# Attention with a product-key FFN on one core: three PSUM banks for the row maxima and two for the scores, alternating in TensorE's order

## The chip, the cores and the metric

The kernel runs on one core of a Trainium2 chip. The metric is the device time of one execution in microseconds (us), launch to end. One profiled execution was taken as well; its trace gives start and duration of each instruction, the granted clock of TensorE and the waits.

## What is computed

For each of four sequences of 512 tokens with 128 channels, 16 heads of width 8:

```python
q, k, v = split_heads(x @ Wq), split_heads(x @ Wk), split_heads(x @ Wv)
attn = softmax(einsum('bhqd,bhkd->bhqk', q, k) * e ** -0.5) + bias        # bias from rel_table
out = layernorm(attn @ v, eps=1e-3) * gamma + beta
x = layernorm(x + out)
# FFN: 32 experts, the best 4 per token by a small product of keys
h = x @ hasher_w.T; sim = h @ keys.T; vals, idx = top_k(sim, 4); w = softmax(vals)
out = sum_k w[k] * silu(x @ values_down[idx[k]]) @ values_up[idx[k]]
x = layernorm(x + out * scale)
```

The output has the shape (4, 512, 128) in float32.

## The kernel before

The program is written engine by engine; each engine runs its own list of instructions in order, and semaphores join them. After a preparation the attention runs in **rounds**, one for each sequence t (0 to 3), each of U = 16 **steps** u (four groups of four heads, times four chunks of 128 keys). A fifth round and a tail finish the FFN of the last sequence. The FFN of sequence t-1 and the norms of t-2 are spread as named jobs over the steps of round t (`JOBS`).

In one attention step TensorE has these instructions, for which the text uses short names:

- **S0 to S3** (`scores`, L1014): scores of one head, 128 keys by 512 queries in bfloat16, each a whole PSUM bank of `st_ps`. ScalarE then takes each one's exponential, **E0 to E3** (L645, `probs`).
- **M0 to M3** (`maximum_scores`, L1003): scores the other way round for a head seven steps ahead (`LEAD`), into `sm_ps`. VectorE reduces each to row maxima, **R0 to R3** (L746, `neg_max`). The maxima go back as a shift in the scores: GpSimd splits them (`split_shift`), TensorE turns them (job `shift1` and so on), ScalarE copies them (`shift_rows`), a DMA puts them into `q_stack`.
- **V** (`values`, L1027): the values of the step before, four matrices of 128 by 32 against `probs`, accumulated over four steps in `ov_ps`. V needs E3 of the step before.

What a step u puts between them is decided in `round_` of the TensorE program: the jobs `before` come after M2, the jobs `behind` after M3. Some matter below. `o0` to `o3` turn the finished output of a head group; they need `o_sb`, which ScalarE copies out of `ov_ps` once V has ended its fourth chunk (`o_copy`, L562; in the steps u = 0, 4, 8 and 12). The turn follows in the same step for u = 0, 4 and 8, and at u = 14 for the group that ended at u = 12. `x1t` (u = 5) turns the normed activations, which come out of a long chain over VectorE and GpSimd. `up0` to `up7` are the FFN's second product for the sequence before, `down0` to `down7` its first, `w0` to `w7` spread the expert weights, and `wt` turns them.

ScalarE's order in a step is E0, E1, E2, then `o_copy` if there is one, then the copies for the jobs `before`, then E3, then the copies for the jobs `behind`:

```python
for j in range(J - 1):
    exp(t, u, j)
...
if u and u % C == 0 and attention:
    o_copy(t, u // C - 1, t)
copies(before)
...
    exp(t, u, J - 1)
copies(behind)
```

PSUM has eight banks, all in use: `st_ps` three, `sm_ps` two, `ov_ps`, `mi_ps` and `si_ps` one each. A matmul that writes a bank first waits for the reader of what was there. With `st_ps` rotating over three, a score waits for the exponential three before it (with one exception where a round ends); with `sm_ps` over two, a maximum's matmul waits for the reduction two before it. TensorE's list is strict: what stands behind a waiting matmul waits too.

Of the kernel before, what the change touches and what calls it, by code (L numbers as in the profile page):

```python
# [5 lines left out]
def bass_postln_attention_product_key_ffn(nc, x, w_q, w_k, w_v, rel_table, gamma, beta,  # L6
# [9 lines left out]
    P = 128  # L16
# [30 lines left out]
    with ctx:  # L47
# [172 lines left out]
        def score_bank(k):  # L220


            return 1 if k == U * J - 1 else k % 3

        def scores_since(k):

            return next(n for n in range(1, 5) if score_bank((k - n) % (U * J)) == score_bank(k))


# [37 lines left out]
        def is0(t):  # L267
            return t == 0
# [448 lines left out]
        def _(dve):  # L717
# [20 lines left out]
            def maximum(t, pos, c):  # L738

                n, g = t * U + pos, (pos // J) % G  # L740
                dve.wait_ge(sm_ready, C * n + c + 1)
                if pos % J == 0 and c == 0 and not (is0(t) and pos // J < 2):

                    dve.wait_ge(shift_split, t * G + pos // J - 1)
                col = (pos % J) * C + c
                nc.vector.tensor_reduce(neg_max[:, g % 2, col:col + 1], sm_ps[:, c % 2, :], AX.X, ALU.max,  # L746
                                        negate=True).then_inc(max_ready, 1)
# [213 lines left out]
        def _(pe):  # L961
# [32 lines left out]
            def maximum_scores(t, pos, c):  # L994
# [5 lines left out]
                if not (is0(t) and pos == 0 and c < 2):  # L1000

                    pe.wait_ge(max_ready, k - 1)
                nc.tensor.matmul(sm_ps[:, c % 2, :], q_stack[0:SHIFT_ROW, h, c * P:(c + 1) * P],  # L1003
                                 k_stack[0:SHIFT_ROW, h, :], start=True, stop=True).then_inc(sm_ready, 1)

            def scores(t, u, j):

                n, g, kc, k = t * U + u, u // C, u % C, u * J + j
                if j == 0 and kc == 0:
                    pe.wait_ge(shift_loaded[g], 16 * t + 16)  # L1010
                if not (is0(t) and k < 3):

                    pe.wait_ge(probs_ready, J * n + j + 1 - scores_since(k))
                nc.tensor.matmul(st_ps[:, score_bank(k), :], k_stack[:, g * J + j, kc * P:(kc + 1) * P],  # L1014
# [177 lines left out]
            def round_(t, attention, experts, more, late):  # L1192
# [7 lines left out]
                for u in range(U):  # L1200
# [15 lines left out]

                    spread = not any(here(n, *kind) and n[:2] in ("do", "up") for n in JOBS.get(u - 1, ([], []))[1])
                    score(*range(1 + spread))
                    maxima(0)
                    score(*range(1 + spread, 3))  # L1220
                    maxima(1)
                    if u and attention:
                        values(t, u - 1)
                    elif u == 0 and experts:
                        values(t - 1, U - 1)
                    maxima(2)
                    jobs(before)
# [36 lines left out]
```

## Time and profile before

| | |
|---|---|
| device time, median of 3 runs | 340.69 us (340.13 to 341.38) |
| the profiled execution | 340.26 us, of which the span from first to last instruction is 338.4 us |
| TensorE matmuls busy | 303.5 us (90% of the span) |
| VectorE busy | 237.6 us (70%) |
| ScalarE busy | 202.6 us (60%) |
| GpSimd busy | 127.8 us (38%) |
| the four attention rounds | 50.4 to 291.8 us of the span |

The difference of 1.86 us between the profiled time and its span lies around the instructions. A matmul's record lasts longer than the matmul occupies the array, so the busy share of TensorE is an upper figure: start-to-start distances are what to read.

### The profile page before, as it was taken

How to read it: one execution, taken by the hardware profiler on the slowest of the kernel's cores; microseconds unless marked ns; L12 is line 12 of the kernel's file. 1: busy time of each engine (PE TensorE's matmuls, PEld its weight loads, DVE VectorE, ACT ScalarE, POOL GpSimd, SP SyncE). 2: the span in 40 equal slices, each digit the busy share in tenths (PEclk: the TensorE clock that was granted, in tenths of full speed). 3: DMA queues.
4: the chain of work that ended last, by engine and by line, in shares of the span. 5: the costliest groups of instructions: out<-in, count | busy, mean ns of one | idle time of the engine just before them, and what ended most of it. 6: DMA issues, size and time to landing. Idle time of an engine off the chain costs nothing. (4 is left out here: it accounts for less than half of the span.)

```text
span 338.4 us, 5001 instructions
## 1 busy us (share of the span) xinstructions
PE 303.5 (90%) x1671; PEld 127.8 (38%) x1671; DVE 237.6 (70%) x525; ACT 202.6 (60%) x396; POOL 127.8 (38%) x204
## 2 busy tenths in 40 slices
PE   4859989999999799999998999999989999768890
PEld 2534332332232243333653433335544332465280
DVE  0836897888789869878568798786677922275733
ACT  2544266676776667798455677985556799502600
POOL 8975100100106621164355511653555026324121
PEclk9998999999999999999999999999999999995997
DMA  5486970279520202020202130202001000001001
GB/s 158 104 244 161 302 196 4 71 264 287 153 71 3 71 4 71 1 70 6 69 1 70 35 70 2 73 1 72 1 0 35 0 2 2 0 2 31 0 0 31
DMA packets 28230, 23.17 MB, mean 68 GB/s; under 512 B 6526, under 2 KB 26670, under 8 KB 28206
## 3 DMA queue, kind: packets, MB, share of 16 engines
q1 hardware_dynamic: 28206, 22.87, 24.6%
q8 instruction: 13, 0.21, 0.3%
q14 instruction: 11, 0.09, 0.1%
HBM read 12.18 MB, written 10.52 MB: 67 GB/s over the span
## 5 line engine op out<-in xcount | busy, mean ns | idle before, releaser
L746 DVE TENSOR_REDUCE neg_max<-sm_ps 128x1 f32<-128x512 f32 x256 | 167.8, 684 | 44.9 <-PE sm_ps L1003 43.9
L645 ACT ACTIVATE probs<-st_ps 128x512 f32<-128x512 f32 x256 | 138.4, 612 | 43.0 <-PE st_ps L1014 43.0
L1003 PE MATMUL sm_ps<-k_stack,q_stack 96*128 96x512 bf16 x256 | 98.3, 385 | 9.4 <-DVE neg_max L746 4.5
L1014 PE MATMUL st_ps<-q_stack,k_stack 128*128 128x512 bf16 x256 | 86.3, 380 | 0.7 <-ACT probs L645 0.7
L1027 PE MATMUL ov_ps<-probs,v_cur 128*32 128x512 f32 x512 | 68.2, 605 | 0.5 <-ACT probs L645 0.5
L1003 PEld LDWEIGHTS sm_ps<-k_stack,q_stack 96*128 96x128 bf16 x256 | 24.6, 97 | 103.3 <-DVE neg_max L746 84.7
L435 POOL TENSOR_TENSOR hid<-hid,w_rows 128x512 f32<-128x512 f32 x26 | 33.1, 1273 | 39.1 <-ACT w_rows L562 33.7
L1014 PEld LDWEIGHTS st_ps<-q_stack,k_stack 128*128 128x128 bf16 x256 | 25.3, 99 | 24.9 <-ACT probs L645 6.8
L1048 PEld LDWEIGHTS si_ps<-up_sb,hid 128*128 128x128 f32 x256 | 30.6, 192 | 1.0
L1048 PE MATMUL si_ps<-up_sb,hid 128*128 128x128 f32 x256 | 31.0, 276 | 0.0
L1108 PE MATMUL mi_ps<-x_t,down_sb 128*128 128x512 f32 x48 | 24.8, 598 | 0.3 <-ACT shift_rows L562 0.3
L801 DVE SCALAR_TENSOR_TENSOR hid<-tanh_sb,mi_ps 128x512 f32<-128x512 f32 x24 | 16.3, 681 | 12.1 <-ACT tanh_sb L682 12.1
L682 ACT ACTIVATE tanh_sb<-mi_ps 128x512 f32<-128x512 f32 x24 | 14.6, 608 | 10.4 <-PE mi_ps L1108 10.1
L407 POOL COPY v_cur<-v_all 128x128 f32<-128x128 f32 x16 | 4.5, 289 | 41.1 <-PE ov_ps L1027 41.1
L1027 PEld LDWEIGHTS ov_ps<-probs,v_cur 128*32 128x32 f32 x512 | 10.1, 108 | 22.6 <-issue 17.1
L392 POOL CAST shift_parts<-neg_max 128x16 bf16<-128x16 f32 x16 | 3.1, 196 | 39.9 <-DVE neg_max L746 28.5
L562 ACT ACTIVATE w_rows<-si_ps 128x512 f32<-128x512 f32 x24 | 15.2, 632 | 1.7 <-PE si_ps L1113 1.7
L562 ACT ACTIVATE o_sb<-ov_ps 128x512 f32<-128x512 f32 x16 | 9.7, 606 | 5.3 <-PE ov_ps L1027 5.1
L777 DVE BATCH_NORM_STATS2 stats<-z 128x6 f32<-128x128 f32 x32 | 7.5, 281 | 6.7 <-POOL z L520 6.7
L416 POOL TENSOR_SCALAR veps<-mv 128x4 f32<-128x4 f32 x8 | 1.8, 225 | 26.8 <-DVE mv L786 19.3
L562 ACT ACTIVATE x_t<-si_ps 128x512 f32<-128x512 f32 x4 | 2.4, 598 | 14.7 <-PE si_ps L1032 14.7
L1108 PE MATMUL st_ps<-x_t,down_sb 128*128 128x512 f32 x16 | 10.2, 782 | 0.3 <-DVE hid L801 0.3
(143 smaller groups left out, 295.1 us busy)
## 6 DMA issues: line engine op xcount, KB each, us to landing
stack_dram<-parts SPq DMA_DIRECT2D x18, 384.0 KB, 4.4
q_stack<-stack_dram SPq DMA_DIRECT2D x16, 288.0 KB
k_stack<-stack_dram SPq DMA_DIRECT2D x16, 288.0 KB
stack_dram<-parts SPq DMA_DIRECT2D x6, 288.0 KB, 5.0
x_sb<-L_attn_x SPq DMA_DIRECT2D x4, 256.0 KB, 3.2
out<-y_out SPq DMA_DIRECT2D x4, 256.0 KB, 2.5
stack_dram<-parts SPq DMA_DIRECT2D x6, 96.0 KB, 2.0
down_sb<-L_ffn_values_down SPq DMA_DIRECT2D x1, 512.0 KB, 7.6
```

The costliest lines, as they stand in the source:

```text
L435: nc.gpsimd.tensor_tensor(hid[:, j], hid[:, j], w_rows[:, j], ALU.mult).then_inc(weighed, 1)
L562: return nc.scalar.activation(dst, src, ACT.Copy, scale=scale)
L645: nc.scalar.activation(probs[:, u % 2, j, :], st_ps[:, score_bank(u * J + j), :], ACT.Exp, scale=SCORE_SCALE).then_inc(probs_ready, 1)
L682: nc.scalar.activation(tanh_sb[:, j % 3, :], down_bank(t, j), ACT.Tanh, scale=0.5).then_inc(act_step, 1)
L746: nc.vector.tensor_reduce(neg_max[:, g % 2, col:col + 1], sm_ps[:, c % 2, :], AX.X, ALU.max, negate=True).then_inc(max_ready, 1)
L777: i = nc.vector.bn_stats(into[:, c, :], src[:, c, :])
L801: nc.vector.scalar_tensor_tensor(out=hid[:, j], in0=tanh_sb[:, j % 3, :], scalar=1.0, in1=down_bank(t, j), op0=ALU.add, op1=ALU.mult).then ...
L1003: nc.tensor.matmul(sm_ps[:, c % 2, :], q_stack[0:SHIFT_ROW, h, c * P:(c + 1) * P], k_stack[0:SHIFT_ROW, h, :], start=True, stop=True).then ...
L1014: nc.tensor.matmul(st_ps[:, score_bank(k), :], k_stack[:, g * J + j, kc * P:(kc + 1) * P], q_stack[:, g * J + j, :], start=True, stop=True ...
L1027: i = nc.tensor.matmul(ov_ps[j * TILE:(j + 1) * TILE, :], v_cur[:, kc, g * J + j, :], probs[:, u % 2, j, :], start=(kc == 0), stop=(kc == ...
L1048: i = nc.tensor.matmul(si_ps[:, c * P:(c + 1) * P], hid[:, j, c * P:(c + 1) * P], up_sb[:, j, :], start=(j == 0 and c == 0), stop=(j == FJ ...
L1108: i = nc.tensor.matmul(down_bank(t, j), down_sb[:, j * NJ:(j + 1) * NJ, :], x1_t[:], start=True, stop=True)
```

## The change

Of the five banks of the two tiles one changes hands. The third bank of `st_ps` goes from the scores to the maxima that are computed within the rounds (the first 28 of sequence 0, `EARLY`, keep the two banks of `sm_ps`). The waits follow: a score waits for the exponential two before it, a maximum's matmul for the reduction three before it. And the order within a step changes: scores and maxima alternate, and the third score moves from ahead of V to behind it. ScalarE's, VectorE's and GpSimd's orders stay as they are, and so does the number of instructions.

```diff
         def score_bank(k):
-            return 1 if k == U * J - 1 else k % 3
-
-        def scores_since(k):
-
-            return next(n for n in range(1, 5) if score_bank((k - n) % (U * J)) == score_bank(k))
+            return k % 2
+
+        def max_bank(m):
+
+            if m < EARLY:
+                return sm_ps[:, m % 2, :]
+            n = (m - EARLY) % 3
+            return st_ps[:, 2, :] if n == 2 else sm_ps[:, n, :]
...
-                    pe.wait_ge(max_ready, k - 1)
-                nc.tensor.matmul(sm_ps[:, c % 2, :], q_stack[0:SHIFT_ROW, h, c * P:(c + 1) * P],
+                    pe.wait_ge(max_ready, k - 2 if k >= EARLY + 2 else k - 1)
+                nc.tensor.matmul(max_bank(k), q_stack[0:SHIFT_ROW, h, c * P:(c + 1) * P],
...
-                if not (is0(t) and k < 3):
-
-                    pe.wait_ge(probs_ready, J * n + j + 1 - scores_since(k))
+                if not (is0(t) and k < 2):
+
+                    pe.wait_ge(probs_ready, J * n + j - 1)
...
-                    spread = not any(here(n, *kind) and n[:2] in ("do", "up") for n in JOBS.get(u - 1, ([], []))[1])
-                    score(*range(1 + spread))
+                    score(0)
                     maxima(0)
-                    score(*range(1 + spread, 3))
+                    score(1)
                     maxima(1)
                     if u and attention:
                         values(t, u - 1)
                     elif u == 0 and experts:
                         values(t - 1, U - 1)
+                    score(2)
                     maxima(2)
```

The first place is TensorE's order in round 0 from V in step u = 4 to V in step u = 5, around the job `o0` (the turn of `o_sb` into `si_ps`). `ov_ps` is V, `st_ps<-q_stack,k_stack` a score, `<-k_stack,q_stack` a maximum. Before:

```order
L1027 MATMUL ov_ps<-probs,v_cur 32x512 x4
L1003 MATMUL sm_ps<-k_stack,q_stack 128x512
L1014 MATMUL st_ps<-q_stack,k_stack 128x512
L1003 MATMUL sm_ps<-k_stack,q_stack 128x512
L1032 MATMUL si_ps<-ident,o_sb 128x128 x4
L1014 MATMUL st_ps<-q_stack,k_stack 128x512 x2
L1003 MATMUL sm_ps<-k_stack,q_stack 128x512
L1014 MATMUL st_ps<-q_stack,k_stack 128x512
L1003 MATMUL sm_ps<-k_stack,q_stack 128x512
L1027 MATMUL ov_ps<-probs,v_cur 32x512 x4
```

And the same stretch in the changed kernel:

```order
L1028 MATMUL ov_ps<-probs,v_cur 32x512 x4
L1015 MATMUL st_ps<-q_stack,k_stack 128x512
L1004 MATMUL sm_ps<-k_stack,q_stack 128x512
L1015 MATMUL st_ps<-q_stack,k_stack 128x512
L1004 MATMUL sm_ps<-k_stack,q_stack 128x512
L1033 MATMUL si_ps<-ident,o_sb 128x128 x4
L1015 MATMUL st_ps<-q_stack,k_stack 128x512
L1004 MATMUL st_ps<-k_stack,q_stack 128x512
L1015 MATMUL st_ps<-q_stack,k_stack 128x512
L1004 MATMUL sm_ps<-k_stack,q_stack 128x512
L1028 MATMUL ov_ps<-probs,v_cur 32x512 x4
```

S2 now stands between V and M2 instead of between M0 and M1, and one maximum in three goes to `st_ps`. ScalarE's piece for this place, which is the same in both kernels but for the line numbers, has the copy between the third and the fourth exponential of a step (the last row of exponentials ahead of it ends with an E2, the next begins with an E3):

```order
L646 ACTIVATE probs<-st_ps 128x512 x12
L563 ACTIVATE o_sb<-ov_ps 128x512
L646 ACTIVATE probs<-st_ps 128x512 x8
```

What moved against it is the matmul that feeds the E2 of that row. The second place is step u = 3 of round 2, with the jobs `up6` and `up7` (`si_ps<-up_sb,hid`), to V of step u = 4. Before:

```order
L1027 MATMUL ov_ps<-probs,v_cur 32x512 x4
L1003 MATMUL sm_ps<-k_stack,q_stack 128x512
L1048 MATMUL si_ps<-up_sb,hid 128x128 x4
...
L1014 MATMUL st_ps<-q_stack,k_stack 128x512
L1003 MATMUL sm_ps<-k_stack,q_stack 128x512
L1014 MATMUL st_ps<-q_stack,k_stack 128x512 x2
L1003 MATMUL sm_ps<-k_stack,q_stack 128x512
```

And changed:

```order
L1028 MATMUL ov_ps<-probs,v_cur 32x512 x4
L1015 MATMUL st_ps<-q_stack,k_stack 128x512
L1004 MATMUL sm_ps<-k_stack,q_stack 128x512
L1049 MATMUL si_ps<-up_sb,hid 128x128 x4
...
L1015 MATMUL st_ps<-q_stack,k_stack 128x512
L1004 MATMUL sm_ps<-k_stack,q_stack 128x512
L1015 MATMUL st_ps<-q_stack,k_stack 128x512
L1004 MATMUL sm_ps<-k_stack,q_stack 128x512
```

Here too S2 has gone behind V, and behind the second pair of jobs the scores and maxima alternate.

## Rows read from the trace of the kernel before

**Rows 1.** Windows, rounds and tail: length, PE PEld DVE ACT POOL busy, PEclk, DMA, GB/s.

```profile
50.43:98.15 47.72, 47.48 (x257) 13.93 (x256) 38.91 (x67) 33.97 (x69) 3.95 (x19) 1.00 0.45 140
98.15:161.04 62.89, 60.33 (x318) 20.37 (x317) 52.28 (x115) 46.22 (x93) 25.64 (x44) 1.00 0.16 39
161.04:229.32 68.28, 66.75 (x382) 28.27 (x381) 54.15 (x124) 46.97 (x93) 29.75 (x49) 1.00 0.17 40
229.32:291.77 62.45, 59.56 (x348) 24.92 (x347) 36.65 (x95) 44.71 (x90) 27.89 (x41) 1.00 0.05 14
...
304.00:312.00 8.00, 5.79 (x16) 3.89 (x17) 3.84 (x21) 1.67 (x4) 3.91 (x6) 0.50 0.11 33
```

**Rows 2.** Waits over the whole span: us in total, times, longest.

```profile
PEld sm_ps L1003 <- DVE neg_max L746: 84.7, 142, 1.7
```

**Rows 3.** Timeline of a round-0 step without a job: start, duration, instruction, idle.

```profile
56.61 1.07 PE L1027 MATMUL ov_ps<-probs,v_cur 128*32 128x512 f32 x8
...
57.61 0.39 PE L1003 MATMUL sm_ps<-k_stack,q_stack 96*128 96x512 bf16 x1
...
58.04 1.89 DVE L746 TENSOR_REDUCE neg_max<-sm_ps 128x1 f32<-128x512 f32 x3 [0.61 <-PE sm_ps L1003]
58.06 0.38 PE L1003 MATMUL sm_ps<-k_stack,q_stack 96*128 96x512 bf16 x1
...
58.26 2.06 ACT L645 ACTIVATE probs<-st_ps 128x512 f32<-128x512 f32 x4 [0.97 <-PE st_ps L1014]
58.28 0.60 PE L1014 MATMUL st_ps<-q_stack,k_stack 128*128 128x512 bf16 x2
...
58.79 0.39 PE L1003 MATMUL sm_ps<-k_stack,q_stack 96*128 96x512 bf16 x1
...
59.39 0.39 PE L1003 MATMUL sm_ps<-k_stack,q_stack 96*128 96x512 bf16 x1
```

**Rows 4.** Timeline of the next step, which has the job o0.

```profile
59.70 1.07 PE L1027 MATMUL ov_ps<-probs,v_cur 128*32 128x512 f32 x8
...
60.84 0.60 ACT L562 ACTIVATE o_sb<-ov_ps 128x512 f32<-128x512 f32 x1 [0.52 <-PE ov_ps L1027]
...
61.35 0.60 ACT L645 ACTIVATE probs<-st_ps 128x512 f32<-128x512 f32 x1
...
61.49 0.65 PE L1032 MATMUL si_ps<-ident,o_sb 128*128 128x128 f32 x4
...
61.98 0.60 PE L1014 MATMUL st_ps<-q_stack,k_stack 128*128 128x512 bf16 x2
...
63.16 0.64 PE L1027 MATMUL ov_ps<-probs,v_cur 128*32 128x512 f32 x4
```

**Rows 5.** Timeline, TensorE alone: the last V that begins in round 0's window.

```profile
94.89 1.06 PE L1027 MATMUL ov_ps<-probs,v_cur 128*32 128x512 f32 x8
```

**Rows 6.** Costliest groups: busy, mean ns of one, idle before.

```profile
L562 ACT ACTIVATE shift_rows<-mi_ps 48x128 bf16<-48x128 bf16 x16 | 4.3, 270 | 8.1 <-PE mi_ps L1032 7.7
```

**Rows 7.** Timeline in round 1: the norm chain up to x1t and the V behind it.

```profile
102.61 1.27 POOL L505 TENSOR_TENSOR z<-attn,bias_v 128x512 f32<-128x512 f32 x1 [2.90 <-DVE attn L767]
...
104.30 0.48 DVE L777 BATCH_NORM_STATS2 stats<-z 128x6 f32<-128x128 f32 x2
...
118.97 0.63 PE L1032 MATMUL si_ps<-ident,x 128*128 128x128 f32 x4 [0.91 <-POOL x L425]
...
120.61 0.64 PE L1027 MATMUL ov_ps<-probs,v_cur 128*32 128x512 f32 x4
```

**Rows 8.** Timeline in round 2, around the statistics of u = 3, and u = 5's end.

```profile
178.96 0.49 DVE L777 BATCH_NORM_STATS2 stats<-z 128x6 f32<-128x128 f32 x2 [2.61 <-POOL z L520]
...
180.09 0.39 PE L1003 MATMUL sm_ps<-k_stack,q_stack 96*128 96x512 bf16 x1 [0.72 <-DVE neg_max L746]
...
188.89 1.07 PE L1027 MATMUL ov_ps<-probs,v_cur 128*32 128x512 f32 x8
```

**Rows 9.** Timeline at the end of round 3.

```profile
291.77 1.07 PE L1027 MATMUL ov_ps<-probs,v_cur 128*32 128x512 f32 x8 [0.47 <-ACT probs L645]
```

More of the change, by code:

```diff
@@ L745, in maximum @@
                 col = (pos % J) * C + c
-                nc.vector.tensor_reduce(neg_max[:, g % 2, col:col + 1], sm_ps[:, c % 2, :], AX.X, ALU.max,
+                nc.vector.tensor_reduce(neg_max[:, g % 2, col:col + 1], max_bank(C * n + c), AX.X, ALU.max,
                                         negate=True).then_inc(max_ready, 1)
```

## Prediction, before the changed kernel was run

> **What bounds the kernel now.** I read the windows first, cut at the starts of V where a round begins. In the four rounds TensorE is busy for 47.5 of 47.7, 60.3 of 62.9, 66.8 of 68.3 and 59.6 of 62.5 us, at a granted clock of 1.00 [rows 1]; VectorE for 38.9, 52.3, 54.2 and 36.7 us, ScalarE for 34.0, 46.2, 47.0 and 44.7 us. So TensorE's list sets the time, with its waits in it. The waits name one partner above all: weight loads for a maximum waited 84.7 us in 142 pieces for VectorE [rows 2]. That sum is no gain to be had, since a weight load runs ahead beside matmuls. What a wait costs is read from start to start.
>
> A step of round 0 without a job runs from V at 56.61 to V at 59.70: 3.09 us [rows 3, 4]. A score or a maximum holds TensorE for 0.22 us (58.06 to 58.28), V for 1.00 (56.61 to 57.61), and 0.31 lies between the last maximum and V (59.39 to 59.70). Eight of the first kind, the last at 0.31, and V make 7 x 0.22 + 0.31 + 1.00 = 2.85. The other 0.24 us are M0 and M1: M0 at 58.79 instead of 58.72, M1 at 59.39 instead of 59.23. Each starts 0.06 after the reduction two before it ended (three reductions from 58.04 to 59.93, one each 0.61). That wait is what three banks remove.
>
> **What the change puts in its place.** I take V's start as zero. From the rows: a score's matmul is recorded for 0.38 and its exponential begins 0.04 later, so 0.42 after the score began; exponentials follow each other at 0.48 (four in 2.06, the last 0.62 long) and one takes 0.60; a matmul that waits starts 0.06 after what it waits for ends [rows 3].
>
> *A step without a job.* S2 now starts at 1.00, M2 1.22, S3 1.44, M3 1.66. E2 runs 1.42 to 2.02, E3 1.90 to 2.51. With two banks the next S0 waits for E2: 2.08 instead of 1.88. M0 2.30. S1 waits for E3: 2.57 instead of 2.52. M1 2.79, V 3.10. So the step takes 3.10 against 3.09: the wait for VectorE has become one for ScalarE, of the same size. No reduction is waited for any more: M0's bank was freed by R1, M1's by R2. Eleven steps of round 0 and two of round 1 are of the kind of [rows 3]; price about 0.
>
> *A step with a shift job and nothing behind M3* (u = 2, 6, 9 in round 0). The copy of the shift (0.27, [rows 6]) stands between E2 and E3 and holds ScalarE for some 0.21, so E3 ends at 2.71 and S1 starts at 2.77: 3.30 in place of 3.09. Before, only S2 had to wait for E3, and it stood later. 3 x 0.21 = +0.6.
>
> *A step with o_copy and its turn* (u = 4, 8 and 0). Before, E2 was done early and `o_copy` began 0.07 after V's record ended (60.84; V 59.70 + 1.07). The turn began at 61.49, the scores behind it at 61.98 and V at 63.16: 3.46 us [rows 4]. Now ScalarE, in order, must first run E2, whose matmul stands behind V: E2 at 1.42, `o_copy` 1.90 to 2.50, turn at 2.56 instead of 1.79, S0 at 3.05, then 0.22 each to M1 at 3.71, V 4.02. That is +0.56 for u = 4 in round 0, and by the same working +0.5 for u = 8 in all four rounds and for u = 0 in round 1. Rounds 2 and 3 cover it at u = 0: `up0` and `up1` stand ahead of the turn. At u = 14 the turn `o2` needs `mi_ps`, which the shift copy frees at 2.17 now, and E3 is later: +0.2 in each of rounds 0 to 2.
>
> The Trainium skill (PSUM — Partial Sum Buffer, Engine vs sequencer instructions) says that ScalarE's queue is strictly first in, first out; the order of [rows 4], copy, then E3, agrees, and it is this that speaks against the change. Were the copy free to pass E2, the turn would start at 1.88 and the step would stay at 3.4.
>
> *The last step of a round* (u = 15) had a one-off wait because of the exception in the bank rule: 94.89 to 98.15, 3.26 us [rows 1, 5]. It becomes an ordinary 3.10: -0.16 in rounds 0, 1 and 2.
>
> Round 0: 0.56 + 0.5 + 0.6 + 0.2 - 0.2 = **+1.7**.
>
> *Round 1.* Its start carries the late turn `o3`. Attend follows it on VectorE, then a chain over GpSimd: z at 102.61, statistics at 104.30, at last `x1t` at 118.97, for which TensorE waits idle 0.91 us, and V at 120.61 [rows 7]. With `o3` at 2.56 instead of 1.88, M0 of u = 1 starts at 3.27 instead of 2.78, and z 0.5 later. The statistics stand behind R3, whose matmul M3 is now at 1.66 after V instead of 1.51, so they start 0.7 later. All the rest of the chain follows at its own pace, and what TensorE gains at u = 4 (M3 no longer waits for R1 behind the statistics) is lost in front of `x1t`. V at 120.61 becomes 121.3: +0.7. Then +0.5 at u = 8; u = 9 and 10, whose maxima wait for a VectorE busy with the top-4, give 0.15 back; u = 14 and 15 together 0. **+1.1**.
>
> *Round 2.* At u = 3 VectorE waits for GpSimd's z until 178.96 and then is busy without a gap. M0 of u = 4 waits for R2 until 180.09 [rows 8], where 179.21 was possible. With three banks it needs R1, long done, and M1 needs R2: V comes 1.0 earlier. Against this the statistics start 0.22 later, because S2 ahead of M2 and the jobs puts M3, and so R3, 0.22 later. VectorE's unbroken queue allows the rest of the gain to last: V at the end of u = 5 at 188.2 instead of 188.89, **-0.7**. From u = 8 on as in round 1, +0.4. Together **-0.3**.
>
> *Round 3.* -0.7 in its first half, +0.5 at u = 8, +0.2 at u = 9 (the shift copy, later, holds `down3` back). From u = 9 on no maxima are left, and ScalarE has about as much to do as TensorE; E2, fed only after V, leaves it short gaps: +0.3 at u = 11 and 12. In the last step S2 goes behind V, so V(15), which waited 0.47 us for E3 [rows 9], comes +0.5 later still; with the remainders **+1.0**. The tail is not touched.
>
> Sum: 1.7 + 1.1 - 0.3 + 1.0 = +3.5 us. Against the profiled execution (340.26, which stands 0.43 below the median of the runs) that is **343.8 us**, about 1% slower.
>
> **Bounds.** The price of the late `o_copy` is at least 0 (if something else allowed the turn at 1.88) and at most 0.77 (turn 2.56 against 1.79, with nothing taken back); six times, 0 to 4.6, where the sum has 3.0: I take the worked value, since each piece is a row. The shift step is 0 to 0.27. The gain in rounds 2 and 3 is 0 (the chain behind the statistics eats it, as in round 1) to 1.0 each. The granted clock I leave at 1.00.
>
> **Rivals.**
>
> *The trade comes out even* (0.20). The turn's delay is hidden, or the maxima's waits in rounds 1 to 3 are worth more than I give them. For it: all of the 84.7 us hang on VectorE. Against it: [rows 4] shows nothing that could cover the turn. 343.8 - 3.0 = 340.8 us.
>
> *Faster: VectorE was the brake and nothing replaces it* (0.08). The thirteen plain steps fall to 2.85 (-3.1), rounds 2 and 3 give 1.0 each at u = 3, the rest cancels: 340.26 - 5.1 = 335.2 us. It decides if an exponential's bank is free by 1.88, that is if E2 ends by 1.82; the row has 2.02, and every exponential there takes 0.6. It would also need `o_copy` not to slip behind E2.
>
> *Much slower: ScalarE gets starved everywhere* (0.07). If E2's lateness runs on through steps with two copies and a tanh (u = 11 to 13, three rounds) at 0.2 to 0.4 each, another 2 to 3 us: about 346.5. Against it: those steps hold TensorE over 4 us, more than ScalarE's seven operations at 0.48.
>
> *The clock falls* (0.01). TensorE now waits briefly for scores in each step; in rounds 0 to 3 it did so for maxima at a granted clock of 1.00, while 304 to 312 us, with TensorE idle before, has 0.50, the lower of its two levels [rows 1]. One round at that level would add over 20 us to its 47.7. The Trainium skill (TensorE: Matmul & The Clock Gate, A second HAM failure mode: psum-queue depth-cycling) tells of such short pauses at PSUM queues bringing the clock down again and again; by that rule the change would go far past my range, but the clock of 1.00 over 16 steps with two pauses each does not agree with it.
>
> **How the numbers follow.** Forecast 0.64, even 0.20, faster 0.08, much slower 0.08 with the clock. The forecast's own range, from its bounds, is 342.4 to 345.4; to leave out no more than 2 in 10, the whole reaches down to the even case and up to the starved one: 340.4 to 346.0. What differs by less than 0.5% (1.7 us) can't be told from no change: slower than 342.4 holds the forecast but for a piece of its lower edge, and the starved case: 0.70; same 0.22; faster 0.08.
>
> **What the new profile should show.** Plain steps of round 0 at 3.1 us with waits of scores for `probs` in place of maxima for `neg_max`; `o0` at 2.56 after V and that step at 4.0; shift steps at 3.3; `neg_max` waits down to a fraction of 84.7; round 0 at 49.4 us, rounds 1, 2 and 3 at 64.0, 68.0 and 63.4. I am wrong if `o_copy` starts at 1.14 after V, if plain steps fall below 3.0, or if TensorE's clock leaves 1.00.

## The result, and the profile after

| | before | after |
|---|---|---|
| device time, median (4 runs each) | 340.58 us (340.13 to 341.38) | 345.61 us (344.35 to 347.60) |
| the profiled execution, and its span | 340.26, 338.4 us | 345.83, 343.9 us |
| the four rounds | 241.34 us | 246.14 us |

The change makes the kernel slower: ratio 1.0150, 95% interval 1.0098 to 1.0203. The forecast was 343.8 us, with a range of 340.4 to 346.0. The measured 345.61 lies in that range, but above the forecast's own bounds (342.4 to 345.4): it is inside only because the range was drawn up to a rival that did not come true.

The windows of the four rounds, cut at the starts of V as in [rows 1] (same columns), say where the time went:

```profile
50.03:100.08 50.05, 46.98 (x253) 12.53 (x257) 39.22 (x68) 34.51 (x68) 4.13 (x19) 1.00 0.43 133
100.08:164.04 63.96, 59.41 (x311) 19.75 (x316) 52.14 (x115) 46.13 (x93) 25.23 (x43) 1.00 0.15 39
164.04:232.26 68.22, 65.86 (x374) 27.79 (x380) 53.96 (x124) 46.96 (x93) 29.71 (x48) 1.00 0.16 40
232.26:296.17 63.91, 59.22 (x342) 25.10 (x348) 36.58 (x95) 45.79 (x91) 28.23 (x41) 1.00 0.06 14
```

Against 47.72, 62.89, 68.28 and 62.45 us the rounds take 2.33 and 1.07 us more, 0.06 less and 1.46 more, together +4.80. TensorE, VectorE and ScalarE are busy for as long as before, to 1.1 us in each round, at the same granted clock. (Some matmul records are missing in this trace, so TensorE's busy time reads a little low.) What was added is waiting. The profiled executions differ by 5.57 us; the 0.77 us beyond the rounds are -0.40 in the preparation and +1.16 in the tail, and belong to the last section.

In the waits over the whole span (who waited for whom, us in total, times, longest), the partner has changed:

```profile
PEld st_ps L1015 <- ACT probs L646: 73.3, 114, 1.0
...
PEld sm_ps L1004 <- DVE neg_max L747: 10.1, 27, 0.7
```

The maxima's 84.7 us [rows 2] are down to 10.1 (in the plain steps of round 0 TensorE waits for no reduction, as forecast), and the scores' loads now wait 73.3 us for exponentials.

A step without a job in round 0, from V to V (timeline; TensorE's maxima and the other engines left out), which answers to [rows 3]:

```profile
50.03 1.06 PE L1028 MATMUL ov_ps<-probs,v_cur 128*32 128x512 f32 x8
...
51.03 0.39 PE L1015 MATMUL st_ps<-q_stack,k_stack 128*128 128x512 bf16 x1
...
51.46 2.16 ACT L646 ACTIVATE probs<-st_ps 128x512 f32<-128x512 f32 x4 [0.94 <-PE st_ps L1015]
...
52.11 0.39 PE L1015 MATMUL st_ps<-q_stack,k_stack 128*128 128x512 bf16 x1
...
52.60 0.39 PE L1015 MATMUL st_ps<-q_stack,k_stack 128*128 128x512 bf16 x1
...
53.13 0.64 PE L1028 MATMUL ov_ps<-probs,v_cur 128*32 128x512 f32 x4
```

The step takes 3.10 us, as before (3.09). S2 starts 1.00 after V, its exponential at 1.43, and the score that needs S2's bank at 2.08, which is 1.08 after S2. Issued back to back it would have started at 1.88.

The step with the job `o0`, which answers to [rows 4]:

```profile
59.51 1.06 PE L1028 MATMUL ov_ps<-probs,v_cur 128*32 128x512 f32 x8
...
60.51 0.39 PE L1015 MATMUL st_ps<-q_stack,k_stack 128*128 128x512 bf16 x1
...
60.93 0.60 ACT L646 ACTIVATE probs<-st_ps 128x512 f32<-128x512 f32 x1 [0.89 <-PE st_ps L1015]
...
61.42 0.59 ACT L563 ACTIVATE o_sb<-ov_ps 128x512 f32<-128x512 f32 x1
...
62.07 0.66 PE L1033 MATMUL si_ps<-ident,o_sb 128*128 128x128 f32 x4 [0.52 <-ACT o_sb L563]
...
63.53 0.64 PE L1028 MATMUL ov_ps<-probs,v_cur 128*32 128x512 f32 x4
```

The copy starts 1.91 after V instead of 1.14, behind E2. The turn starts at 2.56 instead of 1.79, TensorE stands still for 0.52 us in front of it, and the step takes 4.02 us instead of 3.46.

The copy costs time in a place where the forecast had put nothing, in round 0's u = 12, which copies `o_sb` but has no turn in the same step. Before, the copy ran right behind V (1.13 after its start) and the step took 3.09 us (timeline; of TensorE only the two V):

```profile
85.23 1.06 PE L1027 MATMUL ov_ps<-probs,v_cur 128*32 128x512 f32 x8
...
86.36 0.60 ACT L562 ACTIVATE o_sb<-ov_ps 128x512 f32<-128x512 f32 x1 [0.52 <-PE ov_ps L1027]
...
88.32 1.06 PE L1027 MATMUL ov_ps<-probs,v_cur 128*32 128x512 f32 x8
```

After:

```profile
86.57 1.06 PE L1028 MATMUL ov_ps<-probs,v_cur 128*32 128x512 f32 x8
...
88.48 0.59 ACT L563 ACTIVATE o_sb<-ov_ps 128x512 f32<-128x512 f32 x1
...
89.62 0.39 PE L1015 MATMUL st_ps<-q_stack,k_stack 128*128 128x512 bf16 x1 [0.37 <-ACT probs L646]
...
90.16 0.64 PE L1028 MATMUL ov_ps<-probs,v_cur 128*32 128x512 f32 x4
```

It takes 3.59 us. The copy holds ScalarE for 0.48, E3 is that much later, and S1 of the next step, which needs E3's bank, waits at 89.62.

Round 2, where a gain was expected from the third bank (V of u = 3; M0, M1 and V of u = 4; and V at the end of u = 5; answers to [rows 8]):

```profile
178.68 1.06 PE L1028 MATMUL ov_ps<-probs,v_cur 128*32 128x512 f32 x8
...
182.56 0.38 PE L1004 MATMUL sm_ps<-k_stack,q_stack 96*128 96x512 bf16 x1
...
183.32 0.39 PE L1004 MATMUL sm_ps<-k_stack,q_stack 96*128 96x512 bf16 x1 [0.16 <-DVE neg_max L747]
...
183.64 1.06 PE L1028 MATMUL ov_ps<-probs,v_cur 128*32 128x512 f32 x8
...
191.20 1.06 PE L1028 MATMUL ov_ps<-probs,v_cur 128*32 128x512 f32 x8
```

The step u = 3, with the two pairs of `up` jobs and the statistics' chain behind it, takes 4.96 us where it took 5.85. M0 of u = 4 stood 0.72 us idle for a reduction before (180.09) and now starts at 182.56 without idle time; M1 waits 0.16, as it did before. So the third bank does pay there. Counted from the round's start, V at 191.20 stands 0.69 earlier than V at 188.89 did (27.16 us into the round instead of 27.85).

The last V of round 3, which answers to [rows 9], stood 0.47 us idle before and now 0.74:

```profile
296.17 1.06 PE L1028 MATMUL ov_ps<-probs,v_cur 128*32 128x512 f32 x8 [0.74 <-ACT probs L646]
```

### The profile page after: what moved, and what is told of

It is laid out like the page before. It is cut to its first block and busy times, and to the rows that moved or that the text cites. A ratio compares the mean times of both kernels' runs of the same rounds, so it can differ in the third digit from the quotient of the medians.

```text
span 343.9 us, 4976 instructions
## 1 busy us (share of the span) xinstructions
PE 301.2 (88%) x1646; PEld 126.6 (37%) x1671; DVE 237.0 (69%) x525; ACT 204.0 (59%) x396; POOL 127.7 (37%) x204
## 3 DMA queue, kind: packets, MB, share of 16 engines
q1 hardware_dynamic: 28206, 22.87, 24.0%
## 5 line engine op out<-in xcount | busy, mean ns | idle before, releaser
L646 ACT ACTIVATE probs<-st_ps 128x512 f32<-128x512 f32 x256 | 144.1, 600 | 61.9 <-PE st_ps L1015 47.0
L747 DVE TENSOR_REDUCE neg_max<-sm_ps 128x1 f32<-128x512 f32 x180 | 119.7, 684 | 35.7 <-PE sm_ps L1004 35.1
L1015 PE MATMUL st_ps<-q_stack,k_stack 128*128 128x512 bf16 x231 | 87.3, 383 | 2.3 <-ACT probs L646 1.1
L1004 PE MATMUL sm_ps<-k_stack,q_stack 96*128 96x512 bf16 x180 | 68.4, 382 | 6.4 <-DMA k_stack<-stack_dram 3.6
L747 DVE TENSOR_REDUCE neg_max<-st_ps 128x1 f32<-128x512 f32 x76 | 52.0, 684 | 12.0 <-PE st_ps L1004 11.7
L1015 PEld LDWEIGHTS st_ps<-q_stack,k_stack 128*128 128x128 bf16 x256 | 25.0, 98 | 90.1 <-ACT probs L646 73.3
L1049 PEld LDWEIGHTS si_ps<-up_sb,hid 128*128 128x128 f32 x256 | 32.2, 201 | 1.7
L1049 PE MATMUL si_ps<-up_sb,hid 128*128 128x128 f32 x256 | 32.6, 284 | 0.0
L1004 PE MATMUL st_ps<-k_stack,q_stack 96*128 96x512 bf16 x76 | 28.9, 380 | 1.8 <-issue 1.1
L1004 PEld LDWEIGHTS sm_ps<-k_stack,q_stack 96*128 96x128 bf16 x180 | 17.5, 98 | 24.0 <-DVE neg_max L747 10.1
L1028 PEld LDWEIGHTS ov_ps<-probs,v_cur 128*32 128x32 f32 x512 | 10.1, 108 | 26.0 <-issue 19.6
L563 ACT ACTIVATE w_rows<-si_ps 128x512 f32<-128x512 f32 x24 | 14.5, 605 | 0.0
```

The costliest lines, as they stand in the source:

```text
L563: return nc.scalar.activation(dst, src, ACT.Copy, scale=scale)
L646: nc.scalar.activation(probs[:, u % 2, j, :], st_ps[:, score_bank(u * J + j), :], ACT.Exp, scale=SCORE_SCALE).then_inc(probs_ready, 1)
L747: nc.vector.tensor_reduce(neg_max[:, g % 2, col:col + 1], max_bank(C * n + c), AX.X, ALU.max, negate=True).then_inc(max_ready, 1)
L1004: nc.tensor.matmul(max_bank(k), q_stack[0:SHIFT_ROW, h, c * P:(c + 1) * P], k_stack[0:SHIFT_ROW, h, :], start=True, stop=True).then_inc(sm ...
L1028: i = nc.tensor.matmul(ov_ps[j * TILE:(j + 1) * TILE, :], v_cur[:, kc, g * J + j, :], probs[:, u % 2, j, :], start=(kc == 0), stop=(kc == ...
L1049: i = nc.tensor.matmul(si_ps[:, c * P:(c + 1) * P], hid[:, j, c * P:(c + 1) * P], up_sb[:, j, :], start=(j == 0 and c == 0), stop=(j == FJ ...
```

## Experiments

Theory A is the forecast's: the change trades a wait for VectorE for one for ScalarE of equal size, and loses because E2, fed only after V, holds the copies behind it. Theory B, its rival, changes with the question and stands in each expectation. All lengths of rounds below are from V to V in one profiled execution of each kernel; the last column is the sum of the four.

| kernel | round 0 | 1 | 2 | 3 | sum |
|---|---|---|---|---|---|
| before | 47.72 | 62.89 | 68.28 | 62.45 | 241.34 |
| after | 50.05 | 63.96 | 68.22 | 63.91 | 246.14 |
| 1: banks only | 51.74 | 70.81 | 75.95 | 70.43 | 268.93 |
| 2: order only | 51.49 | 64.32 | 69.28 | 64.05 | 249.14 |
| 3: after, copies ahead of E2 | 48.25 | 62.29 | 67.33 | 63.03 | 240.90 |
| 4: before, S2 late at the copies | 49.11 | 64.07 | 69.07 | 63.42 | 245.67 |
| 5: before, copies ahead of E2 | 47.94 | 62.91 | 68.31 | 62.46 | 241.62 |
| 6: as 3, two banks for maxima | 50.01 | 62.85 | 68.52 | 63.97 | 245.35 |
| 7: as 3, third bank back at the end | 48.25 | 62.31 | 67.32 | 62.05 | 239.93 |
| 8: as 7, round 0's copies behind E3 | 47.63 | 62.30 | 67.31 | 62.05 | 239.29 |
| 9: as 8, third bank back a step later | 47.63 | 62.30 | 67.32 | 62.06 | 239.31 |
| 10: after, half of each exponential | 46.06 | 63.18 | 67.65 | 61.58 | 238.47 |

### 1. The banks alone

The new banks, in TensorE's old order.

```diff
-                    score(0)
+                    spread = not any(here(n, *kind) and n[:2] in ("do", "up") for n in JOBS.get(u - 1, ([], []))[1])
+                    score(*range(1 + spread))
                     maxima(0)
-                    score(1)
+                    score(*range(1 + spread, 3))
...
-                    score(2)
                     maxima(2)
```

> The changed kernel's banks (two for scores, three for maxima) with the order of before (S2 ahead of V, S0 S1 together). Theory A (the two score banks are bearable only because V separates S1 from S2): S2 can start 1.08 us after S0 at the earliest (0.42 to the exponential, 0.60 exponential, 0.06), where the order leaves 0.66; so steps with down or up jobs behind become about 0.4 us longer than in the changed kernel (some 24 of them), plain steps 3.31 instead of 3.10, while the late copy goes away (-3.5): about 354 us, far above both kernels. Theory B (banks alone make the effect, the order does nothing): the late copy goes away and nothing is added, 341 to 342 us.

Measured: 368.91 us, ratio 1.0817 (1.0795 to 1.0839). The direction is as Theory A has it, and a plain step of round 0 takes 3.32 us, as worked out; but the loss is twice what was expected. Most of it lies in the steps with `down` and `up` jobs, and a timeline of round 1's u = 12 shows why (TensorE and ScalarE):

```profile
157.93 0.60 ACT L683 ACTIVATE tanh_sb<-mi_ps 128x512 f32<-128x512 f32 x1 [0.21 <-PE mi_ps L1109]
157.95 0.38 PE L1015 MATMUL st_ps<-q_stack,k_stack 128*128 128x512 bf16 x1
...
158.43 0.59 ACT L563 ACTIVATE w_rows<-si_ps 128x512 f32<-128x512 f32 x1
158.90 1.68 ACT L646 ACTIVATE probs<-st_ps 128x512 f32<-128x512 f32 x3
159.56 0.39 PE L1015 MATMUL st_ps<-q_stack,k_stack 128*128 128x512 bf16 x1 [0.79 <-ACT probs L646]
```

The score at 157.95 has its exponential only at 158.90, because ScalarE has the tanh and a `w_rows` copy ahead of it in its list. The third score, two banks behind, waits until 159.56. I had expected such steps to be 0.4 us longer than in the changed kernel. TensorE stands idle for 0.79 us here (0.53 in u = 5 to 10 of this round, 0.79 to 0.80 in u = 11 to 13), and the steps u = 5 to 7 and 9 to 13 are 0.49 to 0.97 us longer than in the changed kernel. With two banks and no V between the second and the third score, what stands ahead of the first exponential in ScalarE's list reaches TensorE.

### 2. The order alone

The new order, with three banks for the scores and two for the maxima.

```diff
-            return k % 2
-
-        def max_bank(m):
...
+            return 1 if k == U * J - 1 else k % 3
...
-                    pe.wait_ge(max_ready, k - 2 if k >= EARLY + 2 else k - 1)
-                nc.tensor.matmul(max_bank(k), q_stack[0:SHIFT_ROW, h, c * P:(c + 1) * P],
+                    pe.wait_ge(max_ready, k - 1)
+                nc.tensor.matmul(sm_ps[:, c % 2, :], q_stack[0:SHIFT_ROW, h, c * P:(c + 1) * P],
```

> The changed kernel's order with the banks of before (three for scores, two for maxima). Theory A: waits for the exponentials vanish, but M0 and M1 wait for reductions again, and as S2 now pushes M2 and M3 0.22 later, a plain step takes 3.31 us; the copy stays late (turn 2.56 us after V at u = 4 and 8), and the gain of rounds 2 and 3 at u = 3 to 5 is gone: 349 to 351 us, slower than the changed kernel. Theory B (the third score bank given away is what costs): 341 to 343 us.

Measured: 349.22 us, ratio 1.0254 (1.0212 to 1.0295), as Theory A has it. A plain step (timeline, TensorE's starts and the reductions):

```profile
64.18 1.07 PE L1027 MATMUL ov_ps<-probs,v_cur 128*32 128x512 f32 x8
...
65.83 2.48 DVE L746 TENSOR_REDUCE neg_max<-sm_ps 128x1 f32<-128x512 f32 x4 [0.19 <-PE sm_ps L1003]
...
66.58 0.39 PE L1003 MATMUL sm_ps<-k_stack,q_stack 96*128 96x512 bf16 x1
...
67.17 0.39 PE L1003 MATMUL sm_ps<-k_stack,q_stack 96*128 96x512 bf16 x1
67.49 0.64 PE L1027 MATMUL ov_ps<-probs,v_cur 128*32 128x512 f32 x4
```

It takes 3.31 us. Four reductions in a row last 2.48, the first begins 1.65 after V since M2 stands behind S2, and M0 and M1 wait for them. So the order alone costs 7.8 us in the rounds, the banks alone 27.6, both together 4.8: each needs the other.

### 3 and 5. The copies ahead of E2, in the changed kernel and in the one before

The same edit in both: ScalarE's output copies (`o_copy`) move from behind E2 to ahead of it. The copies for the jobs `before` stay behind E2.

```diff
-                        for j in range(J - 1):
+                        for j in range(J - 2):
                             exp(t, u, j)
...
                         o_copy(t, u // C - 1, t)
+                    if attention:
+                        exp(t, u, J - 2)
                     copies(before)
```

> The changed kernel with ScalarE's copy of the finished head group ahead of E2 instead of behind it. Theory A (the late copy is the largest term): the copy starts 1.14 us after V again, the turn at 1.88, the steps u = 4 and 8 fall from 4.0 to about 3.4 us, and u = 12 loses part of its wait too: 345.6 - 3.7, 341.5 to 342.5 us. Theory B (two score banks slow ScalarE all over, the copy is only where it shows): 344.5 to 345.5 us, the wait moves to the next score.

> Control: the kernel before, with only ScalarE's copy of the finished head group moved ahead of E2. Theory A (E2 is late only where S2 stands behind V): E2 has long run when V ends, so nothing waits less, and E2 now waits behind the copy: E2 and E3 come some 0.5 us later at u = 0, 4, 8 and 12, which costs score waits in a few steps: 340.5 to 343 us. Theory B (copy first is a gain of its own, whatever the order): about 337 to 338 us, 3 or more below before.

Measured: in the changed kernel 339.37 us over 10 runs, ratio to before 0.9957 (0.9939 to 0.9975), so 6.2 us less than the changed kernel. In the kernel before, where E2 was fed early, 340.97 us over 10 runs, ratio 1.0000 (0.9980 to 1.0020). The o0 step of the changed kernel with this edit (timeline):

```profile
58.95 1.06 PE L1030 MATMUL ov_ps<-probs,v_cur 128*32 128x512 f32 x8
...
60.08 0.60 ACT L563 ACTIVATE o_sb<-ov_ps 128x512 f32<-128x512 f32 x1 [0.59 <-PE ov_ps L1030]
...
60.83 0.60 PE L1035 MATMUL si_ps<-ident,o_sb 128*128 128x128 f32 x4
...
62.25 0.64 PE L1030 MATMUL ov_ps<-probs,v_cur 128*32 128x512 f32 x4
```

The copy starts 1.13 after V, the turn at 1.88 without idle time, and the step takes 3.30 us (the prediction had put 3.4 for it). That is 0.16 less than before the change: S2, which stood behind the turn there, now stands ahead of it and fills part of the time in which ScalarE copies. The rounds lose 5.24 us in all, nearly all of it in ten of the steps with an `o_copy`: 0.72 to 0.79 in each of six whose turn follows at once, 0.29 at u = 12 of round 0 and 0.10 to 0.12 at the other three u = 12. This is the test of the cause: one place in ScalarE's order takes away 5.24 us where the score is late. Where it isn't, in the kernel before, the same edit gives nothing back; the rounds get 0.28 longer, 0.22 of it at round 0's u = 12. What is left after it is not even, though: against the kernel before, rounds 0 and 3 still take 0.53 and 0.58 us more (the shift steps, u = 12 and u = 14 in round 0; the end of round 3), and rounds 1 and 2 take 0.60 and 0.95 less.

ScalarE took nothing out of turn in any of these: in 3 the copy passed E2 only because the list said so. The Trainium skill (PSUM — Partial Sum Buffer, Engine vs sequencer instructions) calls that queue strictly first in, first out, and both kernels' rows agree.

### 4. The late score alone, in the kernel before

S2 behind V in the steps u = 0, 4 and 8 only; banks and all other steps as before.

```diff
+                    behind_v = u in (0, 4, 8)
...
-                    score(*range(1 + spread, 3))
+                    score(*range(1 + spread, 2 if behind_v else 3))
...
+                    if behind_v:
+                        score(2)
                     maxima(2)
```

> The kernel before, its banks and its order, but with S2 behind V in the steps u = 0, 4 and 8 alone. It prices the late copy by itself. Theory A: about 0.5 us in each of the six to seven steps whose turn follows at once, minus what the wait for VectorE covers at u = 4 of rounds 2 and 3: 343 to 344.5 us. Theory B (a score bank to spare hides it): within 0.5 us of before, 340.6.

Measured: 347.18 us, ratio 1.0168 (1.0132 to 1.0205). The o0 step of round 0 (timeline):

```profile
61.00 1.06 PE L1027 MATMUL ov_ps<-probs,v_cur 128*32 128x512 f32 x8
...
62.91 0.59 ACT L562 ACTIVATE o_sb<-ov_ps 128x512 f32<-128x512 f32 x1
...
63.56 0.66 PE L1032 MATMUL si_ps<-ident,o_sb 128*128 128x128 f32 x4 [0.52 <-ACT o_sb L562]
...
65.23 1.07 PE L1027 MATMUL ov_ps<-probs,v_cur 128*32 128x512 f32 x8
```

Copy at 1.91 and turn at 2.56 after V, with 0.52 us idle: the same three numbers as in the changed kernel, with the old banks. So the late score alone makes this wait. The step takes 4.23 us instead of 3.46; 0.22 of that is a score that the step before has no longer, and each turn was priced without it. That is where my sum was too small: the rounds take 4.33 us more, where about 3 were expected. Eleven scores moved, 2.42 us of TensorE's work, but of the eleven steps ahead of them only six became shorter (u = 7 and u = 15, by 0.17 to 0.20 each, 1.1 us in all); the other five, u = 3 and round 0's u = 7, kept their length. In the plain ones of these M1 still waits 0.21 us for a reduction, so the room is not used; for u = 3 of rounds 1 to 3 that reason is not shown. Two more steps (u = 5 of rounds 2 and 3) give 0.12 each. The rest up to the 6.0 us between the medians is not in the rounds but in the preparation and the tail (51.72 and 48.2 us in the profiled run; no kernel here has longer ones), so this kernel's ratio says less than its rounds.

### 6. What the third bank of the maxima is worth

As 3, but the maxima keep two banks (one of the eight then stands empty in the rounds).

```diff
-            if m < EARLY:
-                return sm_ps[:, m % 2, :]
-            n = (m - EARLY) % 3
-            return st_ps[:, 2, :] if n == 2 else sm_ps[:, n, :]
+            return sm_ps[:, m % 2, :]
...
-                    pe.wait_ge(max_ready, k - 2 if k >= EARLY + 2 else k - 1)
+                    pe.wait_ge(max_ready, k - 1)
```

> The changed kernel with copy first (339.4 us), but the maxima use two banks, the third stays empty; so two banks for each. It prices the third bank of the maxima. Theory A: plain steps wait for reductions and take 3.31 instead of 3.10 us (M1 needs R3, whose matmul stands 0.22 later in this order), and u = 3 to 5 of rounds 2 and 3 lose 0.8 each: 344.5 to 346.5 us. Theory B (the maxima's third bank only moves a wait): 339 to 340.5 us.

Measured: 344.07 us, ratio 1.0107 (1.0081 to 1.0133); the rounds take 4.45 us more than with three. The gain from the third bank is real: 0.2 us in each plain step (3.31 against 3.10), 1.76 in round 0, 0.56 in round 1, 1.19 in round 2, 0.94 in round 3. In the change it was there all the time, and had been spent by the lost bank of the scores and the late copies.

### 7, 8 and 9. Toward a better version

From u = 9 of round 3 on there are no maxima left, so 7 gives the third bank back to the scores there and puts S2 ahead of V again. 8 adds, in round 0 alone, that the shift copies (u = 2, 6, 9) and the output copy of u = 12, which nothing in that step waits for, go behind E3. 9 is 8 with the bank handed back one step later.

```diff
+        def three(t, u):
+
+            return t == B - 1 and u >= U - LEAD
...
+                    if three(t, u):
+                        score(2)
                     elif u == 0 and experts:
...
-                    score(2)
+                    if not three(t, u):
+                        score(2)
```

```diff
+                    late = is0(t) and u in (2, 6, 9, 12)
...
+                    if late:
+                        exp(t, u, J - 1)
+                    if late and u % C == 0:
+                        o_copy(t, u // C - 1, t)
```

```diff
-            return t == B - 1 and u >= U - LEAD
+            return t == B - 1 and u > U - LEAD
```

> The changed kernel with copy first (339.4 us), and in round 3 from u = 9 on, where no maxima are left, the third bank goes back to the scores and S2 back ahead of V. Theory A (round 3's second half lost 1.5 us against before because E2 is fed only after V): those steps return to the lengths of before, 22.3 us from V of u = 8 to V of u = 15 in place of 23.8, 337.6 to 338.4 us. Theory B (the steps there are bound by ScalarE's amount of work, not by its feeding): 339 to 340 us.

> As the one before, and in round 0 the shift copy (u = 2, 6, 9) and the output copy at u = 12, which nothing needs at once, go behind E3 on ScalarE. Theory A: the waits of S0 and S1 for E2 and E3 in these four steps shrink to those of a plain step: 3.25 to 3.10 us three times and 3.30 to 3.10 once, -0.6 us more: 337.0 to 337.8. Theory B (the copies' 0.2 us are hidden): no change against the one before.

> As the kernel with late copies in round 0, but the scores get their third bank back from u = 10 of round 3 instead of from u = 9. In the one before, the step at the hand-over took 4.35 us instead of 3.73, since its first score waits for the last reduction. Theory A: the wait is gone one step later, and the stretch from V of u = 8 keeps its gain but for about 0.1: rounds sum 0.5 us less, 337.4 to 338.2 us. Theory B (the hand-over's wait moves along with it): no change.

Measured: 7: 339.40 us (12 runs), ratio 0.9960 (0.9937 to 0.9984). 8: **338.39 us** (6 runs), ratio 0.9927 (0.9901 to 0.9952). 9: 338.93 us (12 runs), ratio 0.9960 (0.9938 to 0.9982).

In 7 the end of round 3, from V of u = 9 on, takes 22.23 us instead of 23.82, as before the change (22.34). But the step ahead of it, where the bank is handed over, takes 0.62 more. The first score for u = 9 waits there for the last reduction and starts 0.41 later than in 3, and S2 of u = 9, now ahead of V, adds its 0.22:

```profile
267.74 0.82 PE L1026 MATMUL st_ps<-q_stack,k_stack 128*128 128x512 bf16 x3 [0.24 <-DVE neg_max L755]
```

Net -0.97 in the rounds. The median of 7 does not show it, and missed the 337.6 to 338.4 us that had been expected without the handing over. In 8 round 0 gives 0.62 more, as worked out: the shift steps fall from 3.25 to 3.11 us, u = 12 from 3.30 to 3.10. 9 wins the 0.63 of the handing over (39.19 instead of 39.82) and loses 0.64 in the step after (22.87 instead of 22.23). That is not the same wait moved. In step u = 9 TensorE now stands idle for `shift_rows`, ahead of `down3`:

```profile
268.42 1.13 PE L1125 MATMUL mi_ps<-x_t,down_sb 128*128 128x512 f32 x2 [0.47 <-ACT shift_rows L569]
```

This is the late copy again: with S2 behind V at u = 9, the shift copy stands behind an E2 that is fed late. 3 has the same 0.48 us there; 7, with S2 ahead of V, starts these matmuls without idle time.

8 and 9 are the best versions found, and they can't be told apart: their rounds take 239.29 and 239.31 us, and the intervals of their ratios overlap. By its median 8 is 0.7% below the kernel before and about 2% below the changed one.

### 10. Is there anything below the wait for the scores?

The changed kernel, with each exponential over half of its columns; the other half of `probs` is a constant, set once (not shown in the cut), so the output is not that of the reference.

```diff
-                nc.scalar.activation(probs[:, u % 2, j, :], st_ps[:, score_bank(u * J + j), :], ACT.Exp,
+                nc.scalar.activation(probs[:, u % 2, j, 0:S // 2], st_ps[:, score_bank(u * J + j), 0:S // 2], ACT.Exp,
```

> The changed kernel with exponentials over the first 256 of 512 queries only; the other half of the probabilities is a constant set once at the start, so half of the exponentials is left out. Theory A (plain steps wait for E2 and E3, nothing else is behind them): an exponential ends some 0.2 us sooner, S0 and S1 no longer wait, a plain step of round 0 falls from 3.10 to 2.85 us, TensorE's own sum, and the turn at u = 4 starts at about 2.35 after V instead of 2.56. Theory B (VectorE or TensorE's own pace is the limit right beneath): plain steps stay above 3.0.

Measured (one profiled run): 337.78 us, span 336.0. A plain step (timeline, TensorE and ScalarE):

```profile
50.94 1.07 PE L1031 MATMUL ov_ps<-probs,v_cur 128*32 128x512 f32 x8
...
52.36 1.69 ACT L647 ACTIVATE probs<-st_ps 128x256 f32<-128x256 f32 x4 [1.20 <-PE st_ps L1018]
...
52.82 0.38 PE L1018 MATMUL st_ps<-q_stack,k_stack 128*128 128x512 bf16 x1
...
53.78 0.64 PE L1031 MATMUL ov_ps<-probs,v_cur 128*32 128x512 f32 x4
```

The step takes 2.85 us, to the last digit the sum of TensorE's own work that the forecast had made from [rows 3, 4]: with exponentials of 0.38 us the score comes at 1.88 after V and nothing waits, not for VectorE either. The late turn stays, shorter: `o_copy` still stands behind E2, and the turn starts 2.35 after V (59.60 to 61.95) instead of 2.56, as expected.

## Why the forecast held, and where its sum was short

The direction and the two causes held; the sum was 1.3 us short in the rounds. Another 0.77 us of the profiled difference lies outside them, where the forecast had nothing.

| step of the forecast | worked out | measured |
|---|---|---|
| plain step | 3.10 us, price 0 | 3.10 us (three of them 3.13) |
| shift step of round 0 | 3.30 | 3.25 |
| turn after V, o0 step | 2.56, 4.02 | 2.56, 4.02 |
| u = 8 and u = 0 | +0.5 each | +0.56 each in rounds 0, 1 |
| u = 14, u = 15 of round 0 | +0.2, -0.16 | +0.21, -0.14 |
| u = 12 of round 0 | nothing | **+0.50** |
| round 0 | +1.7 | **+2.33** |
| round 1 | +1.1 (up to u = 5: +0.7) | +1.07 (+0.57) |
| round 2 | -0.3 (up to u = 5: -0.7) | -0.06 (-0.69) |
| round 3 | +1.0 | **+1.46** |
| all rounds | +3.5 | +4.80 |

- **The equal trade in a plain step** is right, and experiments 2 and 10 show its two halves: without the third bank of the maxima the step would be 3.31 us, without the wait for ScalarE 2.85.
- **The late copy** is right as a mechanism and is shown by three runs: 4 makes it alone, with the same 0.52 us of idle time; 3 takes it away; 5 shows that, where E2 is fed early, the copy behind it costs nothing that moving it gives back.
- **The term that was mis-sized is round 0's sum, "0.56 + 0.5 + 0.6 + 0.2 - 0.2 = +1.7".** It priced `o_copy` only where a turn waits for it. I had stated the other way in which a copy costs, for the shift steps (it pushes E3 back, and S1 waits for E3's bank), and did not apply it to the copy of u = 12, which is longer: +0.50. That step stood among the "eleven steps of round 0" priced at about 0. The other 0.13 are small: u = 3, 7 and 11 at 3.13 (+0.12), the turn of u = 8 (+0.06), the shift steps (-0.12), and hundredths. In rounds 1 to 3 the copy of u = 12 costs 0.11, 0.11 and, with what else stands there, 0.22.
- **Round 3's end** was also too small. Its first half is as forecast, -0.69, and u = 8 gives +0.57. From V of u = 9 to the last V the time went from 22.34 to 23.92: u = 9 +0.31 (I had 0.2), u = 11 and 12 +0.34 (0.3), u = 15 +0.49 (0.5), and u = 10, 13 and 14 +0.46, where I had only a remainder of 0.2. The prediction gave one reason for all of it, E2 fed only after V. Experiment 2, which has that order but three banks for the scores, takes it apart: it has the losses of u = 9 and 15 too (3.72 and 2.57 us), but 3.10, 3.32 and 3.43 us in u = 10, 11 and 13, within 0.05 of before, and at u = 14 it is 0.11 faster than before. From V of u = 9 on it takes 23.22 us: 0.88 of the 1.58 us come with the order alone, and the rest only with two banks as well. Experiment 7 turns both back and takes 1.59 us off the 23.82 of experiment 3.
- **Round 1's agreement is partly luck.** Up to u = 5 it was +0.57 where +0.7 was worked out, and the rest made up for it: +0.11 at u = 12, where nothing was put, and +0.57 instead of +0.5 at u = 8.
- **Round 2's second half** is +0.63 where +0.4 was worked out: u = 8 +0.56, u = 12 +0.11 and u = 14 +0.17, against -0.14 at u = 15 and small change.
- **The tail** was left as it was, and as a claim on the change that holds; what moved there is the clock, below.
- **The rivals.** That the trade comes out even is refuted by the change itself, but the kernel that it describes exists: it is experiment 3, with 240.90 us in the rounds against 241.34. "Faster" named its own condition, an exponential's bank free by 1.88 after V; with whole exponentials it is free at 2.08, and experiment 10, which meets the condition, gets the step of 2.85 us that this rival had worked out. "Much slower" put 0.2 to 0.4 us on each of u = 11, 12 and 13 in three rounds. Rounds 1 and 2 have 0.00, 0.11 and 0.00 to 0.01 there, as its counter-argument had it; round 3 has 0.10, 0.23 and 0.10. That the median came near its 346.5 is no sign for it. "The clock falls" is refuted for the rounds: 1.00 in all four, in every kernel run here. The Trainium skill (TensorE: Matmul & The Clock Gate, A second HAM failure mode: psum-queue depth-cycling) tells of a kernel in which short pauses of this kind made the clock swing; the rounds here do not agree with it. The prediction had also named a clock off 1.00 as a sign of being wrong. Outside the rounds the clock does leave 1.00, as it had in the kernel before [rows 1]; the last section has what comes of it.
- **Of the expectations among the experiments** Theory A had the direction in all but 9, but several were wrong in size: the banks alone (354 expected, 368.91 measured), for the copies and tanhs ahead of the first exponential; the late score alone (343 to 344.5, 347.18); the copies ahead of E2 in the changed kernel (341.5 to 342.5, 339.37), where the turn steps fell to 3.30 us and not to 3.4; two banks for each (344.5 to 346.5, 344.07); and 7 and 8 (337.6 to 338.4, 339.40; 337.0 to 337.8, 338.39), where the handing over took back 0.62. In 9 the rival came true, no change in the rounds, though not for its reason.

## What to carry to other kernels

A bank is worth the reuse distance that it takes away: here a score's bank is free again 1.08 us after the score began, so two banks do only as long as no more than two scores fall within 1.08 us and nothing else stands ahead of their reader in its list. Before taking a bank from one pair and giving it to another, walk through every kind of step with the in-order reader's list beside it, and price each other instruction in that list twice: for who waits for its own result, and for who waits for what it delays. When a producer's instruction is moved later, move what stands behind its consumer ahead of it (3: -5.2 us by one line of ScalarE's order), and give buffers back in the phase that no longer needs them, which costs a wait of its own at the handing over.

## What the runs showed beyond the question

The rounds repeat to 0.02 us: round 1 took 62.29, 62.31, 62.30 and 62.30 us in the profiles of experiments 3, 7, 8 and 9. What scatters between executions is the preparation (first V at 49.47 to 51.72 us) and the tail (46.6 to 48.2 us). The kernels of 3 and 7 have the same instructions in both, and differ by 1.31 and 1.2 us there. In the preparation it goes with TensorE's granted clock from 20 to 30 us of the span: 0.66 in four profiles (4, 7, 8 and 10), with the first V at 50.76 us or later, and 0.83 in the other eight, with the first V at 50.45 us or earlier. In the tail it is one piece: the last 64 matmuls of `up` took 7.16 us in four of the twelve profiles (before, 3, 6 and 10) and 8.68 to 8.79 in the other eight. The windows of these pieces, of the kernel before and then of the changed one, the latter in halves and with the stretch ahead of it:

```profile
323.50:330.70 7.20, 7.13 (x64) 6.94 (x63) 1.33 (x3) 0.02 (x1) 1.28 (x1) 1.00 0.00 0
```

```profile
327.40:331.80 4.40, 4.40 (x28) 4.40 (x27) 1.37 (x3) 0.06 (x1) 1.28 (x1) 0.61 0.00 0
331.80:336.30 4.50, 4.40 (x40) 4.20 (x38) 0.00 (x0) 0.00 (x0) 0.00 (x0) 1.00 0.00 0
...
324.00:327.40 3.40, 2.05 (x10) 0.68 (x8) 3.23 (x6) 1.60 (x3) 1.27 (x1) 1.00 0.00 0
```

In the changed kernel's profile TensorE ran most of the first half of this piece at the lower of its two levels, 1.2 GHz (mean granted clock 0.61), and then at 2.4; before, all of it at 2.4. Just ahead of it TensorE had been busy for 2.05 of 3.4 us at a clock of 1.00 in both. It does not go with the kernel, since 3 has 7.16 and 7, with the same tail, 8.79. It makes 1.63 us here, of which 0.47 is won back elsewhere in the tail. Why it falls in one execution and not in another stays open. It is why differences below 1 us were read from the rounds, and only then from the medians.
